# The query-key diagonal of a gated delta rule, summed with a ones matrix from rounded products and exact rests, and three reordered instruction lists

## The edit

The diagonal is no longer four float32 matmuls of 128 by 128 ahead of level 0. GpSimd multiplies keys and queries elementwise (`diagonal_product`), ScalarE rounds the products to the reduced float format that TensorE takes in one pass (`round_diagonal`), GpSimd subtracts to get the rest (`diagonal_left`), and TensorE sums both over the partitions with a ones matrix, 512 columns each, behind level 2. VectorE's `keep_diagonal` moves from ahead of level 0 to ahead of the scaling of level 2. In ScalarE's list the copies `take_t(4)` and `take_x(4)` stand ahead of `square_output` and `silu_gate`, and `take_t(5)` stands ahead of the second square. In GpSimd's list the two calls of `squares_left` follow the key scalings of levels 3 and 4; before, they preceded those of levels 5 and 6. The semaphores are renumbered to match.

```diff
@@ -690,12 +697,10 @@
             def diagonal():
                 if m is None:
                     return
-                wait(pe, unit_ready, m, 1)
-                if b is not None:
-                    wait(pe, k_rows_ready, b, 1)
-                for i in range(B):
-                    last = nc.tensor.matmul(bank[4][:, cols(i)], KR[:, cols(i)], in_order(q_hat[:, cols(i)], i), start=True, stop=True)
-                last.then_inc(diag_done.sem, 1)
+                wait(pe, diag_rest_ready, m, 1)
+                wait(pe, pairs_ready, m, 2)
+                nc.tensor.matmul(bank[4][:], ones_r[:], diag_round[:], start=True, stop=False)
+                nc.tensor.matmul(bank[4][:], ones_r[:], diag_rest[:], start=False, stop=True).then_inc(diag_done.sem, 1)
 
             def level(l):
                 if m is None:
...
@@ -705,7 +710,12 @@
                 else:
                     wait(pe, scaled, m, l)
                     wait(pe, keys_scaled, m, l)
-                    wait(pe, pairs_ready, m, l)
+                if l == 1 and b is not None:
+                    wait(pe, k_rows_ready, b, 1)
+                if l >= 2:
+                    wait(pe, pairs_ready, m, l - 1)
+                if l == 3:
+                    wait(pe, diag_kept, m, 1)
                 to = bank[3 + l % 2][:].rearrange("p (k b m s) -> p k b m s", k=2, b=B, s=1 << l)
                 for i in range(B):
                     second = halves(KQ[:, :, cols(i)], l, 1)
...
@@ -716,7 +726,7 @@
             def transpose_pairs():
                 if m is None:
                     return
-                wait(pe, pairs_ready, m, 2)
+                wait(pe, pairs_ready, m, 1)
                 if b is not None:
                     wait(pe, x_ready, b, LEVELS - 1)
                 for i in range(B):
...
@@ -870,7 +880,6 @@
             project(2, (0, 1))
             inverse_z(1)
             project(2, (2,))
-            diagonal()
             level(0)
             inverse_xt(1)
             refine(c, 1)
...
@@ -884,6 +893,7 @@
             inverse_z(3)
             project(3, (2,))
             level(2)
+            diagonal()
             inverse_xt(3)
             output()
             project(3, (3,))
...
@@ -970,10 +980,9 @@
                 if m is None:
                     return
                 wait_apart(dve, diag_done.sem, diag_done.at(m, 1), dve_waits_passed)
-                if b is not None:
-                    wait_apart(dve, pairs_kept.sem, pairs_kept.at(b, 1), dve_waits_passed)
+                wait_apart(dve, pairs_ready.sem, pairs_ready.at(m, 2), dve_waits_passed)
                 nc.vector.copy_predicated(by_batch(all_pairs[:, 1]), on_each_batch(ident[:].bitcast(I32)),
-                                          by_batch(bank[4][:])).then_inc(pairs_ready.sem, 1)
+                                          by_batch(bank[4][:])).then_inc(diag_kept.sem, 1)
 
             def keep_pairs(l):
 
...
@@ -981,7 +990,12 @@
                     return
                 src = bank[3 + l % 2][:].rearrange("p (k turned m s) -> p k turned m s", k=2, turned=2, s=1 << l)
                 mask = level_mask[:, l].rearrange("p (turned m s) -> p turned m s", turned=2, s=1 << l)
-                wait_apart(dve, pairs_ready.sem, pairs_ready.at(m, l + 1), dve_waits_passed)
+                if l >= 1:
+                    wait_apart(dve, pairs_ready.sem, pairs_ready.at(m, l), dve_waits_passed)
+                elif b is not None:
+                    wait_apart(dve, pairs_kept.sem, pairs_kept.at(b, 1), dve_waits_passed)
+                if l == 2:
+                    wait_apart(dve, diag_kept.sem, diag_kept.at(m, 1), dve_waits_passed)
                 for turned in range(2):
                     at = slice(turned * (UC // 2), (turned + 1) * (UC // 2))
                     nc.vector.copy_predicated(halves(all_pairs[:, :, at], l, 1 - turned),
...
@@ -1093,7 +1107,6 @@
             halo(m, s.m_first, b, v_conv_steps, TAPS - 1, slice(2, 3), v_halo_ready)
             correct_delta(0)
             add_identity_to_z(1)
-            keep_diagonal()
             scale(0)
             keep_pairs(0)
             normalised_output()
...
@@ -1105,6 +1118,7 @@
             add_identity_to_z(3)
             correct_delta(1)
             convolve(0, (2,))
+            keep_diagonal()
             scale(2)
             keep_pairs(2)
             convolve(0, (3,))
...
@@ -1167,17 +1181,29 @@
                 nc.scalar.activation(conv[:, w], pre[:, w, :, 0:P], ACT.Copy,
                                      scale=taps[par][:, w, 0:1]).then_inc(tapped.sem, 1)
 
-            def silu_squares(w):
+            def silu_keys_queries(w):
                 if a is None:
                     return
                 wait(act, qk_conv_steps, a, (w + 1) * (TAPS - 1))
                 if w == 0 and m is not None:
-                    wait(act, diag_done, m, 1)
+                    wait(act, diag_product_ready, m, 1)
                     wait(act, unit_ready, m, 1)
                 nc.scalar.activation(silu[:, w], conv[:, w].rearrange("p b t -> p (b t)"),
                                      ACT.Silu).then_inc(silu_ready.sem, 1)
+
+            def square(w):
+                if a is None:
+                    return
                 wait(act, silu_ready, a, w + 1)
                 nc.scalar.activation(squares[:, w], silu[:, w], ACT.Square).then_inc(squares_ready.sem, 1)
+
+            def round_diagonal():
+                if m is None:
+                    return
+                wait(act, diag_product_ready, m, 1)
+                if b is not None:
+                    wait(act, diag_done, b, 1)
+                nc.scalar.activation(diag_round[:], diag_product[:], ACT.Copy).then_inc(diag_rounded.sem, 1)
 
             def silu_v():
 
...
@@ -1281,6 +1308,7 @@
                 act.dma_start(y_scratch[s.je, :, :, s.he, :].rearrange("b v t -> v b t"),
                               by_batch(y_out[:])).then_inc(y_stored, 16)
 
+            round_diagonal()
             silu_v()
             take_t(1)
             take_x(1)
...
@@ -1291,13 +1319,15 @@
             take_x(2)
             take_t(3)
             take_x(3)
-            silu_squares(0)
+            silu_keys_queries(0)
+            square(0)
+            take_t(4)
+            take_x(4)
             square_output()
             silu_gate()
-            take_t(4)
-            take_x(4)
-            silu_squares(1)
+            silu_keys_queries(1)
             take_t(5)
+            square(1)
             take_x(5)
             take_right_side()
             take_x(6)
...
@@ -1322,7 +1352,7 @@
         def scale_keys(u, odd, l):
 
             if l == 0:
-                wait_apart(pool, unit_ready.sem, unit_ready.at(u, 1), pool_waits_passed)
+                wait_apart(pool, diag_product_ready.sem, diag_product_ready.at(u, 1), pool_waits_passed)
             else:
                 wait_apart(pool, scaled.sem, scaled.at(u, l), pool_waits_passed)
                 wait_apart(pool, keys_scaled.sem, keys_scaled.at(u, l), pool_waits_passed)
...
@@ -1351,8 +1381,22 @@
             nc.gpsimd.tensor_tensor(squares_rest[:, w], conv[:, w].rearrange("p b t -> p (b t)"), squares[:, w],
                                     ALU.subtract).then_inc(squares_rest_ready.sem, 1)
 
+        def diagonal_product(u):
+
+            wait_apart(pool, unit_ready.sem, unit_ready.at(u, 1), pool_waits_passed)
+            if u >= 1:
+                wait_apart(pool, diag_rest_ready.sem, diag_rest_ready.at(u - 1, 1), pool_waits_passed)
+            nc.gpsimd.tensor_tensor(diag_product[:, 0:UC // 2], KR[:, 0:UC // 2], q_hat[:, 0:UC // 2], ALU.mult)
+            nc.gpsimd.tensor_tensor(turned_batches(diag_product[:]), turned_batches(KR[:]), turned_batches(q_hat)[:, :, ::-1],
+                                    ALU.mult).then_inc(diag_product_ready.sem, 1)
+
+        def diagonal_left(u):
+            wait_apart(pool, diag_product_ready.sem, diag_product_ready.at(u, 1), pool_waits_passed)
+            wait_apart(pool, diag_rounded.sem, diag_rounded.at(u, 1), pool_waits_passed)
+            nc.gpsimd.tensor_tensor(diag_rest[:], diag_product[:], diag_round[:], ALU.subtract).then_inc(diag_rest_ready.sem, 1)
+
         def first_x(u, before):
-            wait_apart(pool, pairs_ready.sem, pairs_ready.at(u, 2), pool_waits_passed)
+            wait_apart(pool, pairs_ready.sem, pairs_ready.at(u, 1), pool_waits_passed)
             if before is not None:
                 wait_apart(pool, correction_done.sem, correction_done.at(before, REFINEMENTS), pool_waits_passed)
             nc.gpsimd.tensor_tensor(X[u % 2][:], pairs_first[:], ident_each[:], ALU.add).then_inc(x1_ready.sem, 1)
...
@@ -1362,10 +1406,13 @@
                 squares_left(s.a, 0)
                 squares_left(s.a, 1)
                 return
+            diagonal_product(s.m)
             for l in range(LEVELS):
-                if l >= LEVELS - 2:
```

(19 more changed lines are left out.)

## The computation

```python
q = _short_conv(hidden_states @ Wq, conv_q)   # 4 taps, then silu
k = _short_conv(hidden_states @ Wk, conv_k)
v = _short_conv(hidden_states @ Wv, conv_v)
q = _l2norm(q) * SCALE
k = _l2norm(k)
def step(S, inp):
    qt, kt, vt, gt, bt = inp
    S = S * jnp.exp(gt)[..., None]
    err = jnp.einsum('bhk,bhkv->bhv', kt, S)
    delta = bt[..., None] * (vt - err)
    S = S + kt[..., None] * delta[:, :, None, :]
    ot = jnp.einsum('bhk,bhkv->bhv', qt, S)
    return (S, ot)
S0 = jnp.zeros((B, H, DK, DV))
_, o = jax.lax.scan(step, S0, (q, k, v, g_eff, beta))
y = o * silu(gate)            # then a norm, Wo, a residual, and the experts
```

## The kernel as it stood

| what | before |
|---|---|
| median of three runs | 5799.16 us (5796.24 to 5802.64) |
| profiled execution, its own time | 5794.63 us |
| span of that execution | 5792.9 us |
| mean granted clock of TensorE | 0.987 |
| TensorE matmul busy (PE) | 5546.4 us, 96% |
| TensorE weight load busy (PEld) | 3878.3 us, 67% |
| VectorE busy (DVE) | 4480.6 us, 77% |
| ScalarE busy (ACT) | 3000.7 us, 52% |
| GpSimd busy (POOL) | 1735.1 us, 30% |

### Its profile

How to read it: one execution, slowest core, us unless ns; L and a number is a source line. 1 busy time by engine, 2 the same in 40 slices (tenths; PEclk the granted TensorE clock), 3 DMA queues, 4 the chain that set the end, 5 groups by cost and what they waited for, 6 DMA issues and landing times. The chain is left out here.

```text
span 5792.9 us, 89715 instructions
## 1 busy us (share of the span) xinstructions
PE 5546.4 (96%) x30136; PEld 3878.3 (67%) x30136; DVE 4480.6 (77%) x9483; ACT 3000.7 (52%) x5573; POOL 1735.1 (30%) x1766
## 2 busy tenths in 40 slices
PE   5599999999999999999999999999999999899999
PEld 2377777777777777777777777777777777444444
DVE  7688888888888888888888888888888888211110
ACT  3456666665556566666666666555656665201110
POOL 2233333333333333333333333333333333000000
PEclk8799999999999999999999999999999999999999
DMA  2101110101111111111111111111111110231221
GB/s 76 46 28 37 30 37 28 36 27 36 30 37 30 37 30 36 31 30 37 30 37 30 36 29 35 28 37 30 37 30 38 30 30 24 99 111 51 78 76 49
DMA packets 183711, 235.84 MB, mean 41 GB/s; under 512 B 25048, under 2 KB 128088, under 8 KB 179168
## 3 DMA queue, kind: packets, MB, share of 16 engines
q1 hardware_dynamic: 111072, 188.22, 10.8%
q10 hardware_dynamic: 72192, 41.95, 2.4%
HBM read 183.75 MB, written 46.38 MB: 40 GB/s over the span
## 5 line engine op out<-in xcount | busy, mean ns | idle before, releaser
L685 PE MATMUL bank<-xT,weights 128*128 128x512 f32 x4096 | 2125.4, 606 | 33.5 <-PEq L155 33.5
L1339 POOL TENSOR_TENSOR KR<-KR,decay_u 128x256 f32<-128x256 f32 x768 | 632.2, 823 | 1544.3 <-PE bank L712 1534.5
L712 PEld LDWEIGHTS bank<-KQ,KR 128*128 128x128 f32 x7168 | 906.3, 191 | 191.5 <-issue 180.9
L712 PE MATMUL bank<-KQ,KR 128*128 128x128 f32 x7168 | 960.7, 276 | 7.0 <-DVE KQ L965 6.1
L950 DVE SCALAR_TENSOR_TENSOR conv<-pre,taps,conv 128x512 f32<-128x512 f32 x1152 | 935.8, 812 | 17.2 <-ACT conv L1167 8.0
L965 DVE TENSOR_TENSOR KQ<-KQ,decay_u 128x512 f32<-128x512 f32 x896 | 788.9, 880 | 143.9 <-PE bank L712 143.0
L987 DVE COPY_PREDICATED all_pairs<-level_mask,bank 128x256 f32<-128x256 int32 x1792 | 822.6, 523 | 0.0
L685 PEld LDWEIGHTS bank<-xT,weights 128*128 128x128 f32 x4096 | 662.8, 191 | 186.3 <-issue 164.0
L736 PEld LDWEIGHTS bank<-T_inv,pairs 128*128 128x128 f32 x1536 | 270.4, 189 | 535.8 <-ACT T_inv L1213 290.4
L736 PE MATMUL bank<-T_inv,pairs 128*128 128x128 f32 x1536 | 495.4, 407 | 82.5 <-ACT T_inv L1213 81.9
L1213 ACT ACTIVATE T_inv<-bank 128x256 fp32r<-128x256 f32 x640 | 247.2, 386 | 601.7 <-PE bank L754 597.6
(11 more groups left out here) (168 smaller groups left out, 9214.4 us busy)
## 6 DMA issues: line engine op xcount, KB each, us to landing
decay_u<-decay_scratch SPq DMA_DIRECT2D x128, 510.0 KB
beta_u<-beta_scratch SPq DMA_DIRECT2D x128, 256.0 KB
y_scratch<-y_rn ACTq DMA_DIRECT2D x128, 256.0 KB, 2.3
y_in<-y_scratch SPq DMA_DIRECT2D x32, 1024.0 KB, 4.8
xt<-in_L_attn_hidden_states SPq DMA_DIRECT2D x8, 1024.0 KB, 5.3
x_in<-in_L_attn_hidden_states SPq DMA_DIRECT2D x32, 256.0 KB, 5.1
out<-o_out ACTq DMA_DIRECT2D x32, 256.0 KB, 2.0
w<-in_L_ffn_W SPq DMA_DIRECT2D x8, 704.0 KB, 5.0
```

The costliest lines, as they stand in the source:

```text
L685: last = nc.tensor.matmul(bank[w % 2][:], weights[par][:, w, k, :], xT[:, k, u % J * UC:(u % J + 1) * UC], start=k == 0, stop=k == KC - 1)
L712: last = nc.tensor.matmul(to[:, :, i], KR[:, cols(i)], second if i < COUPLES else second[:, :, ::-1, ::-1], start=True, stop=True)
L1339: nc.gpsimd.tensor_tensor(firsts, firsts, second.to_broadcast([P, 2, UC >> (l + 2), 1 << l]), ALU.mult).then_inc(keys_scaled.sem, 1)
```

## On the chip

The kernel now needs 1.6% more time.

| what | before | after |
|---|---|---|
| median of four runs each | 5799.43 us | 5894.72 us (5891.89 to 5896.64) |
| span of the profiled execution | 5792.9 us | 5892.4 us |
| mean granted clock of TensorE | 0.987 | 0.985 |
| VectorE busy (DVE) | 4480.6 us | 4576.8 us |
| GpSimd busy (POOL) | 1735.1 us | 2058.4 us |

The ratio after to before is 1.0163, 95% interval 1.015 to 1.0176: the kernel became slower by 95 us, 0.74 us in each of the 128 steps. The granted clock is nearly the same, so nearly all of the time went into waits.

The account below looks back on a forecast made before the run. VectorE's gapless run to the last key convolution was taken to set the gain: 0.86 us less one 0.5 us collision, 0.36 us a step, times 128 is 46 us. Predicted 5753 us, range 5690 to 5812.

Parts of the forecast that it names:

- The gain of TensorE: TensorE, each step: the old diagonal's 0.88 us ahead of level 0 goes; new passes behind level 2 leave 0.1 to 0.35 us.
- The sum without collisions: VectorE's run to the last key convolution: starts 0.23 us earlier, a 0.63 us square leaves the way; 0.86 us a step.
- The price of the collisions: VectorE's run beside GpSimd's new work and moved squares: one more collision a step, costing 0.5 us.
- the slower end: Two or more collisions in VectorE's run, or one on its last instructions before the next inverse: -0.14 us, 5817 us.

## Looking back

### Why the prediction was wrong

The main cause: the change moved GpSimd's squares to where VectorE makes the last two convolutions of the keys, for which TensorE's next inverse level waits. That part alone made the kernel before slower by 194 us (5800 to 5994 us), and with that part alone put back the changed kernel took 5700.55 us, 1.7% faster than before. The diagonal and ScalarE's copies were together a gain of 99.5 us, and the squares turned it into a loss of 95 us.

**The gain of TensorE.** The prediction said that the old diagonal held up level 0 by 0.88 us a step, and that the new sums behind level 2 would leave 0.1 to 0.35 us of it. From the first inverse level of the step to level 0 were 2.38 us before (2000.60 to 2002.98) and 1.50 us after (2000.08 to 2001.58): 0.88 us less. From level 2 to the next inverse level were 0.81 us before (2011.39 to 2012.20) and 1.36 us after (2010.17 to 2011.53): 0.55 us more, so that 0.33 us is left. This step held. The row of before from which the 2.38 us is taken:

```profile
2000.60 0.79 PE L736 MATMUL bank<-T_inv,pairs 128*128 128x128 f32 x2
```

**The sum without collisions.** The prediction took VectorE's run, from the start of the levels to the last key convolution, as the limit: it starts 0.23 us earlier, and a square of 0.63 us leaves the way behind it, 0.86 us a step. With the diagonal and the copies but without the moved squares the gain was (5800.09 - 5700.55) / 128 = 0.78 us, so this sum was nearly right. The copies alone gave 73 us, or 0.57 us a step, the diagonal alone 13 us, or 0.10 us, both together 13 us more than these two. Counted from VectorE's first sum of the inverse with the identity, with which a step begins, the run started 0.20 us earlier (3.55 us before, 3.35 after), and with the squares put back the last key convolution ended 0.28 us earlier (21.28 us before, 21.00 in that run). That the run came out so near has luck in it: the prediction left out that VectorE has to wait 0.53 us for the new sum, and an output instruction beside GpSimd's new work takes 1.17 us where it took 0.75 us. Both are paid by a convolution (1.27 to 0.81 us) and a scaling (1.16 to 0.67 us) that now miss a key scaling.

**The price of the collisions.** This step failed. The prediction allowed for GpSimd's new work and its moved squares together one collision of 0.5 us a step, read from a convolution of 1.27 us beside a key scaling, where the undisturbed one took 0.77 us. The moved squares cost 194 / 128 = 1.52 us. Three things were missed:

1. A blocked instruction waits for the rest of the instruction that blocks it. The row that gave the price had a key scaling of 0.74 us as its partner (2007.82 below). The squares' instructions last 1.0 to 1.5 us each: the first convolution began 0.14 us into a rest of 1.27 us and took 1.68 us, where an undisturbed one took 0.77 us.
2. The delay brings the next collision. The first convolution, held back by the rest of the square, pushed the second into the key scaling of level 4, which before began at 2021.22, behind the pair's end at 2021.14: the pair took 2.71 us against 1.53 us.
3. Slack has to be looked up at the place. TensorE waited at the copy behind these convolutions already before the change, so all of it reached TensorE: its wait there was 1.36 us a step with the moved squares, and 0.17 us with the squares put back and all else the same. VectorE's last identity sum, 3 us later, was then late as well, and TensorE waited for that too.

These are the two key scalings in the timeline of before:

```profile
2007.82 0.74 POOL L1339 TENSOR_TENSOR KR<-KR,decay_u 128x256 f32<-128x256 f32 x1 [2.16 <-PE bank L712]
...
2021.22 0.63 POOL L1339 TENSOR_TENSOR KR<-KR,decay_u 128x256 f32<-128x256 f32 x1 [3.52 <-PE bank L712]
```

The prediction named the slower end, two or more collisions in this run, at 5817 us; it came, at three times the price of the one collision allowed for.

**The mechanism.** With the squares moved but replaced by memsets, which read nothing, the kernel took 5797 us, as before, and the pair 1.53 us, though a memset of 0.52 us lay wholly inside it. So it is GpSimd's reading of SBUF that holds back the convolutions, which read two large operands from SBUF. VectorE's instructions with one operand in the accumulation banks show no such cost. These lines of the timeline of the changed kernel stand beside the square of 16.91 to 18.40 and the rest that follows it:

```profile
2016.91 1.49 POOL L1377 TENSOR_TENSOR conv<-silu 128x512 f32<-128x512 f32 x1
...
2017.42 0.76 DVE L1001 COPY_PREDICATED all_pairs<-level_mask,bank 128x256 f32<-128x256 int32 x2
...
2018.08 0.48 DVE L1012 SCALAR_TENSOR_TENSOR pairs<-bank,level_mask 128x128 fp32r<-128x128 f32 x2
2018.48 0.41 DVE L1029 TENSOR_TENSOR ZI<-bank,ident_each 128x256 fp32r<-128x256 f32 x1
```

They take 0.76, 0.48 and 0.41 us, as long as in the kernel before, where no square stood there. The first two are pairs of instructions that copy and mask a level's products, the third is the identity sum. The Trainium skill, "SBUF — State Buffer", section "Who interferes with whom", says that a VectorE instruction with two SBUF inputs contends with a GpSimd instruction that reads SBUF and not with one that only writes it, and that one with at most one SBUF input does not contend outside the two-port modes. The runs agree on each count: 2.71 us for the pair beside reads, 1.53 us beside writes, 0.76 us for the copies. The same page, section "SBUF: two separate sides", says that whichever of the two starts first holds the shared ports for its whole instruction and the other blocks. The first convolution agrees: it began 0.14 us behind the start of the rest of the square and ended 0.55 us behind that one's end.

**The rest of the 194 us.** With the squares alone moved, 160 of the 194 us are the longer wait for the copy (1.48 against 0.23 us a step). The profile shows the other 34 us as clock. In 25 of that run's 128 steps the granted clock fell to 0.50, the lower of its two levels (1.2 GHz), right behind the end of TensorE's wait of 1.48 us; between 2098 and 2100 us, for one, it was 1.00, and between 2101 and 2103 us it was 0.50. Most of the other steps took 38.04 us, 1.25 us more than the 36.79 us of the kernel before, which is the longer wait; those 25 took 39.7 us. 25 times 1.66 us is 41 us, enough for the 34. From 1000 to 4600 us the kernel before has no such step. In the changed kernel, with its wait of 1.36 us, the whole attention has 4.

**What is open.** With only the copies moved, the waits on record shrink by 0.44 us a step and the kernel gains 0.57 us; the other 0.13 us is not accounted for.

### What to carry to other kernels

Before moving GpSimd work, list the VectorE instructions that will run beside it, and mark those with two SBUF operands and those on the path of the limiting engine: one that is both pays the rest of the GpSimd instruction and may slip into the next one. Time such work beside VectorE instructions that take an operand from the accumulation banks, where it cost nothing here. When a change has several independent parts, price each alone: here two gained 73 and 13 us and the third lost 194 us.

### What the runs showed of the hardware that was not expected

The write-only replacement was free for VectorE's convolutions: memsets of 0.84 and 0.52 us ran into the pair, the second wholly inside it, and the pair still took 1.53 us. Not all of VectorE was spared: its copy of the convolution's edge columns, from SBUF to SBUF, took 0.96 us beside a memset and ended with it (at 2021.68 and 2021.65), while the same copy took 0.11 us where GpSimd was idle, in 12 steps of the run with the squares alone moved.

```profile
2020.59 1.06 POOL L1348 MEMSET write_only<- 128x1152 f32 x1
2020.72 0.96 DVE L938 COPY pre<-pre 128x24 f32<-128x24 f32 x1
```
